# Pointwise convolution in 32x32 blocks on row-grouped partitions, residual moved per region

## Time and profile before

| | before |
|---|---|
| median of 3 runs | 2686.62 us (2686.29 to 2687.43) |
| the profiled execution's own time, its span | 2689.66 us, 2687.9 us |
| PE busy | 2438.7 us (91%) |
| DVE busy | 1284.2 us (48%) |
| ACT busy | 1144.5 us (43%) |
| queue q1 (SyncE), share of 16 DMA engines' span | 14.8%, 59.32 MB |
| conv part, where the change acts | about the first 910 us |

### The profile page before, as it was taken

The page is one execution under the profiler, slowest core; times in us unless marked ns, Lnnn a source line. Parts: engine busy times, 40 slices in busy tenths (PEclk is TensorE's granted clock), DMA queues, the critical chain, the costliest instruction groups (busy, mean ns, idle before and its releaser), DMA issues.

```text
span 2687.9 us, 49709 instructions
## 1 busy us (share of the span) xinstructions
PE 2438.7 (91%) x18518; PEld 1596.1 (59%) x18518; DVE 1284.2 (48%) x2922; ACT 1144.5 (43%) x1722; POOL 133.6 (5%) x236
## 2 busy tenths in 40 slices
PE   2999998999999794349999999999999999999999
PEld 1544535354554353337777777777777777777776
DVE  5333332423333125445555555555555555555554
ACT  0444453534444231045444454544445454544544
POOL 3000000000000000200000000000000000000000
PEclk9999999999999895569999999999999999999999
DMA  4434263524433200120000000000000000000000
GB/s 27 48 60 69 44 88 38 83 36 72 59 48 57 36 0 0 37 68 2 2 2 1 2 1 2 1 1 2 1 2 1 2 1 2 1 1 2 1 2 3
DMA packets 70722, 61.03 MB, mean 23 GB/s; under 512 B 42737, under 2 KB 50450, under 8 KB 70623
## 3 DMA queue, kind: packets, MB, share of 16 engines
q1 hardware_dynamic: 59800, 59.32, 14.8%
q10 hardware_dynamic: 10825, 0.31, 0.7%
HBM read 18.58 MB, written 2.41 MB: 8 GB/s over the span
## 4 chain that ended last, share of the span: by engine, by line
PE 47%; ACT 6%; issue 2%; DVE 1%; SPq 0%; DMA 0%; ACTq 0%; POOL 0%; POOLq 0%; DVEq 0%
PE psf L1359 12%; PE psf L1349 11%; PE psf L1392 9%; PE psf L1373 7%; PE psf L1384 3%; PE psf L1365 2%; ACT L1448 1%; ACT L1443 1%; ACT C L1440 1%; PE psf L1389 1%; PE psf L1398 1%; ACT HF L1448 1%; PE psf L1401 1%; DVE ZT L1544 1%; SPq L1259 0%
## 5 line engine op out<-in xcount | busy, mean ns | idle before, releaser
L1448 ACT ACTIVATE HF<-psf 128x768 f32<-128x768 f32 x512 | 387.1, 808 | 258.4 <-PE psf L1349 258.1
L1359 PE MATMUL psf<-HF,CT 128*64 128x384 f32 x2048 | 386.8, 499 | 0.3 <-DVE YT L1514 0.3
L1349 PE MATMUL psf<-R,FD 64*128 64x384 f32 x3072 | 339.5, 352 | 7.8 <-ACT HF L1448 7.8
L1392 PE MATMUL psf<-FW,YT 128*128 128x384 f32 (+1 forms) x1280 | 293.0, 358 | 1.8 <-DVE LT L1530 1.8
L1373 PE MATMUL psf<-FW,ZT 128*128 128x192 f32 x1536 | 291.9, 325 | 0.6 <-DVE ZT L1544 0.6
L1392 PEld LDWEIGHTS psf<-FW,YT 128*128 128x128 f32 (+1 forms) x1280 | 211.8, 189 | 135.2 <-issue 133.2
L1349 PEld LDWEIGHTS psf<-R,FD 64*128 64x128 f32 x3072 | 256.8, 185 | 53.0 <-issue 37.2
L1373 PEld LDWEIGHTS psf<-FW,ZT 128*128 128x128 f32 x1536 | 259.2, 189 | 2.7 <-issue 1.8
L1541 DVE COPY ZS<-psf 128x384 f32<-128x384 f32 x256 | 142.6, 557 | 238.1 <-PE psf L1359 236.7
L1505 DVE TENSOR_TENSOR R<-psf,R 128x384 fp32r<-128x384 f32 x256 | 142.8, 558 | 236.4 <-ACT R L1434 233.5
L1434 ACT ACTIVATE R<-psf 128x384 fp32r<-128x384 f32 x256 | 125.8, 491 | 296.1 <-PE psf L1392 296.1
(11 more groups left out here) (245 smaller groups left out, 2869.6 us busy)
## 6 DMA issues: line engine op xcount, KB each, us to landing
GQ<-G SPq DMA_DIRECT2D x196, 192.0 KB, 5.0
X<-in_x SPq DMA_DIRECT2D x42, 224.0 KB, 5.5
out_tokens<-fo SPq DMA_DIRECT2D x64, 36.8 KB
FW<-in_fw SPq DMA_DIRECT2D x1, 2304.0 KB, 15.8
X<-in_x SPq DMA_DIRECT2D x72, 14.0 KB, 5.3
C<-in_fw SPq DMA_DIRECT2D x2, 384.0 KB
HF<-in_fw SPq DMA_DIRECT2D x4, 192.0 KB
PH<-in_phi SPq DMA_DIRECT2D x1, 512.0 KB, 4.8
```

Source lines behind the costliest of these rows:

```text
L1349: ins = mm(ps[:, HB + 2 * c + img, 0:HH], D[IMG[img], e % 2, pd, P * c:P * c + P], R[IMG[img], e % 2, pr, cols], start=(n == 0), stop=(n = ...
L1359: ins = mm(ps[IMG[img], ZB, 0:HH], CT[:, i // 2 % 2, c, IMG[img]], HF[:, 2 * (i % 2) + c, img, :], start=(c == 0), stop=(c == 1))
L1392: ins = mm(b[:, 0:HH], YT[0:rows, s, py, :], W1[0:rows, pw, HH * i:HH * i + HH], start=(n == 0), stop=(n == 4))
L1448: act.activation(HF[:, 2 * (i % 2) + c, :, :], ps[:, HB + 2 * c:HB + 2 * c + 2, 0:HH], ACT.Gelu_apprx_tanh).then_inc(h_act, 1)
```

```diff
-        G = sb("G", [P, 3, GRID + 1, NREG])
-        GQ = sb("GQ", [P, 3, GRID, NREG])
+        G = sb("G", [P, GRID, HALF, 3, RS])
+        GQ = sb("GQ", [P, GRID + 1, 3 * NREG])
+        DQ = sb("DQ", [P, 2, 3, NREG])
 
...
+        LAST_PARTS = tuple((g, g + 1) for g in range(GRID))
+
+        def d_uses(gy, g):
+
+            return gy * (GRID // 2 + 1 - g % 2) + g // 2
+
+        def residual(g, t):
+
+            return GQ[:, g + 1, :].rearrange("p (b t x) -> p t b x", t=3, x=RS)[:, t]
...
+                for g in range(GRID):
+                    r = gy * GRID + g
+                    sp.wait_ge(dw_act, 3 * (r + 1))
+                    if g >= 2:
+                        sp.wait_ge(pw_mm, 3 * (r - 1))
+                    for q in range(4):
+                        sp.dma_start(DQ[32 * q:32 * q + 32, g % 2, :, :], D[q:P:4, g % 2, :, :]).then_inc(dq[g % 2], 16)
                 if gy < GRID - 1:
                     sp.wait_ge(x_split, (gy + 1) * CHUNKS)
                     rows(gy + 1)
-                for g in range(GRID):
-                    k = int(g >= GROUPS[1][0])
-                    if g == GROUPS[k][0]:
-                        wait(sp, c1_mm, 2 * (gy - 1) + k + 1)
-                    sp.wait_ge(g3, 3 * (gy * GRID + g + 1))
-                    for q in range(4):
-                        sp.dma_start(GQ[32 * q:32 * q + 32, :, g, :], G[q:P:4, :, final_slot(g), :]).then_inc(gq[k], 16)
             sp.wait_ge(wd_ok, REGIONS)
             load_attention_weights(sp.dma_start, a, Y1, next_loaded)
             sp.wait_ge(next_loaded, 16 * 4)
...
                     for t in range(3):
                         k = t // 2
-                        dst = G[:, t, 0:GRID, BC * RS * c:BC * RS * c + BC * RS].rearrange("p g (b x) -> p b g x", b=BC)
+                        dst = G[:, 0:GRID, BC * c:BC * c + BC, t, :].rearrange("p g b x -> p b g x")
                         src = ps[:, s + t, 0:BC * SIDE].rearrange("p (b g x) -> p b g x", b=BC, g=GRID)
                         act.activation(dst, src, ACT.Gelu, bias=b0v[:, k:k + 1]).then_inc(c0_act, 1)
+                    if c == CHUNKS - 1:
+                        act.wait_ge(c0_act, (gy + 1) * CHUNKS * 3)
+                        for (lo, hi), done in zip(LAST_PARTS, gx_last):
+                            for q in range(4):
+                                act.dma_start(GQ[32 * q:32 * q + 32, lo + 1, :],
+                                              G[q:P:4, lo, :, :, :].rearrange("p b t x -> p (b t x)")).then_inc(done, 16)
                     if c == 0 and gy:
...
...
                     for t in range(3):
                         act.wait_ge(pw_add, 3 * (gy * GRID + g) + t + 1)
                         if g:
-                            act.wait_ge(g3, 3 * (gy * GRID + g - 1) + t + 1)
-                        act.activation(G[:, t, final_slot(g), :].rearrange("p (k n) -> p n k", k=4),
-                                       G[:, t, g, :].rearrange("p (n k) -> p n k", k=4), ACT.Gelu).then_inc(g3, 1)
-
-                act.wait_ge(c0_act, (gy + 1) * 3 * CHUNKS)
+                            act.wait_ge(g3, 3 * (gy * GRID + g))
+                        src = residual(g, t).rearrange("p b (x k) -> p b x k", k=4)
+                        dst = GQ[:, g, NREG * t:NREG * t + NREG].rearrange("p (k b x) -> p b x k", k=4, b=HALF)
+                        act.activation(dst, src, ACT.Gelu).then_inc(g3, 1)
+
                 act.wait_ge(bias_ok, gy + 1)
                 for g in range(GRID):
                     r = gy * GRID + g
                     act.wait_ge(dw_mm, r + 1)
-                    if g >= 2:
-                        act.wait_ge(pw_mm, 3 * (r - 1))
+                    wait(act, dq[g % 2], 64 * d_uses(gy, g))
                     for t in range(3):
-                        act.activation(D[:, g % 2, t, :], ps[:, t, :], ACT.Gelu, bias=BD[:, t, g:g + 1]).then_inc(dw_act, 1)
-                    if g >= 1:
-                        last_gelu(g - 1)
-                last_gelu(GRID - 1)
+                        act.activation(D[:, g % 2, t, :], ps[:, (3 if g == 1 else 0) + t, :], ACT.Gelu,
+                                       bias=BD[:, t, g:g + 1]).then_inc(dw_act, 1)
+                    if g >= 3:
+                        last_gelu(g - 3)
+                for g in range(GRID - 3, GRID):
+                    last_gelu(g)
...
                 def add(g):
 
+                    for i, (lo, hi) in enumerate(LAST_PARTS):
+                        if lo == g:
+                            dve.wait_ge(gx_last[i], 64 * (gy + 1))
                     for t in range(3):
                         dve.wait_ge(pw_mm, gy * 21 + 3 * g + t + 1)
-                        v = G[:, t, g, :]
-                        dve.scalar_tensor_tensor(out=v, in0=ps[:, 3 + t, :], scalar=BP[:, t // 2, g:g + 1], in1=v,
-                                                 op0=ALU.add, op1=ALU.add).then_inc(pw_add, 1)
+                        v = residual(g, t)
+                        dve.scalar_tensor_tensor(out=v, in0=ps[:, 3 + t, :].rearrange("p (b x) -> p b x", x=RS),
+                                                 scalar=BP[:, t // 2, g:g + 1], in1=v, op0=ALU.add, op1=ALU.add).then_inc(pw_add, 1)
 
                 for c in range(2, CHUNKS):
                     split(gy, c)
...
+                depthwise_matrices(2)
                 for g in range(GRID):
-                    if g + 2 < GRID:
-                        depthwise_matrices(g + 2)
+                    if g + 3 < GRID:
+                        depthwise_matrices(g + 3)
                     add(g)
                     if g + 2 < GRID:
                         pointwise_matrices(g + 2)
...
             def depthwise(gy, g):
                 r = gy * GRID + g
                 pe.wait_ge(wd_ok, r + 1)
-                if g == 0:
+                if g < 2:
                     pe.wait_ge(c0_act, (gy + 1) * 3 * CHUNKS)
                 else:
-                    pe.wait_ge(dw_act, 3 * r)
+                    pe.wait_ge(dw_act, 3 * (r - 1) if g == 2 else 3 * r)
+                bank = 3 if g == 1 else 0
                 for kx in (1, 0, 2):
                     lo, hi = max(0, 1 - kx), min(RS, RS + 1 - kx)
                     for q in range(4):
                         of = slice(32 * q, 32 * q + 32)
                         for t in range(3):
                             to = 32 * ((q + TURN[t]) % 4)
-                            out = ps[to:to + 32, t, :].rearrange("p (b x) -> p b x", x=RS)[:, :, lo:hi]
-                            v = G[of, t, g, :].rearrange("p (b x) -> p b x", x=RS)[:, :, lo + kx - 1:hi + kx - 1]
-                            ins = mm(out, WD[of, g % 2, t // 2, kx, :], v, start=(kx == 1), stop=(kx == 2))
+                            out = ps[to:to + 32, bank + t, :].rearrange("p (b x) -> p b x", x=RS)[:, :, lo:hi]
+                            v = G[of, g, :, t, lo + kx - 1:hi + kx - 1]
+                            ins = mm(out, WD[of, g % 2, t, kx, :], v, start=(kx == 1), stop=(kx == 2))
                 ins.then_inc(dw_mm, 1)
 
             def pointwise(gy, g):
                 r = gy * GRID + g
                 pe.wait_ge(wp_ok, r + 1)
-                w = WP[:, g % 2, :]
-                d = D[:, g % 2]
-                other = (slice(64, P), slice(0, 64))
-                pe.wait_ge(dw_act, 3 * r + 3)
-                for t in range(2):
-                    wait(pe, pw_add, 3 * (r - 1) + t + 1)
-                    mm(ps[:, 3 + t, :], w[:, 448 * t:448 * t + P], d[:, t, :], start=True, stop=False)
+                if g == 0:
+                    pe.wait_ge(dw_act, 3 * (r + 2))
                 wait(pe, pw_add, 3 * r)
-                mm(ps[:, 5, :], w[:, 320:448], d[:, 2, :], start=True, stop=False)
-                for t in range(2):
-                    mm(ps[:, 3 + t, :], w[other[t], 192:320], d[other[t], 2, :], start=False, stop=True).then_inc(pw_mm, 1)
-                mm(ps[0:64, 5, :], w[:, P:192], d[:, 0, :], start=False, stop=True)
-                mm(ps[64:P, 5, :], w[:, 576:640], d[:, 1, :], start=False, stop=True).then_inc(pw_mm, 1)
+                pe.wait_ge(dq[g % 2], 64 * (d_uses(gy, g) + 1))
+
+                def blocks(src, to, w, start, stop):
+                    for q in range(4):
+                        m, of = slice(32 * q, 32 * q + 32), 32 * ((q + to) % 4)
+                        ins = mm(ps[of:of + 32, 3 + to, :], WP[m, g % 2, w, :], DQ[m, g % 2, src, :], start=start, stop=stop)
+                    return ins
+
+                blocks(2, 2, 6, True, False)
+                blocks(0, 0, 0, True, False)
+                blocks(1, 1, 1, True, False)
+                blocks(0, 2, 4, False, False)
+                blocks(2, 0, 2, False, True).then_inc(pw_mm, 1)
+                blocks(2, 1, 3, False, True).then_inc(pw_mm, 1)
+                blocks(1, 2, 5, False, True).then_inc(pw_mm, 1)
 
             def strided_conv(gy, k):
                 lo, hi = GROUPS[k]
...
```

(191 more changed lines are left out.)

## The result

| | before | after |
|---|---|---|
| median | 2686.45 us | 2814.24 us (2810.95 to 2817.39) |
| ratio | 1 | 1.0478 (1.0464 to 1.0493) |
| the profiled execution's own time, its span | 2689.66 us, 2687.9 us | 2817.39 us, 2815.7 us |
| PE busy | 2438.7 us | 2347.7 us |
| end of the conv part (last third convolution starts) | 908.8 us | 1039.8 us |

The changed kernel is 4.8% slower, though TensorE is busy 91 us less. All of it lies in the conv part: its end moves by 131 us, 18.7 us for each of the seven rows, and the part behind it is 3 us shorter. The first convolution of a row takes what it took.

What follows compares the result with a forecast made beforehand. DMA bytes bound each row: 74 us for 11 MB, 78 us with the last pointwise, against 57.3 us. Between 20 us longer and 5 us with faster runs, about 14 us times seven rows, 98 us, gave 2785 us, range 2690 to 2855 us.

Steps and rivals of the forecast that it cites:

- the TensorE saving: In the seven regions of a row: a region costs about 5.9 us of TensorE, against 7.87 us before.
- the DMA sum: From first convolution's end to last addition: 11 MB at 149 GB/s need 74 us; last transfer lands at 74 to 76 us.
- longer runs are not faster: In the residual's regrouping by DMA: 6 KB runs taken as little faster than 2 KB ones, an estimate.
- the point: Whole kernel: the single forecast of 2785 us, from about 14 us longer per row times seven rows, 98 us.
- issue and first transfer overlap with the DMA time: At a row's start: 17 us of ScalarE issue and a 5.0 us transfer overlap with the DMA time.
- the time of the stretch before: Per row in the kernel before: 53.6 us of regions plus a 3.7 us wait, 57.3 us, against 78 us after.
- the hedge on the run length: Per row: about 14 us longer, taken between 20 us at 149 GB/s and 5 us if 6 KB runs move near 270 GB/s.

## Why the prediction was right, and what it mis-sized

**The main cause.** The change puts twice the bytes into one stretch of each row: the residual and the depthwise result, 5.5 MB each, must both be regrouped by DMA between the end of the row's first convolution and its last addition, and with a queue of work the 16 DMA engines moved about 150 GB/s. That is 74 us of DMA for a stretch that took 58.7 us in the third row, and it took 80.0 us there. With half of the residual moved earlier, while the first convolution still ran, the kernel took 2720.39 us in place of 2814.24 us, with as many transfers issued by ScalarE at the same place. That 94 us of 128 us came back shows that the residual's transfers in the stretch cost the time. That run also cut the runs from 6 KB to 3 KB, so it does not by itself tell the number of bytes from the length of their runs; that the 2 KB runs of the kernel before, too, stood at 149 GB/s with the engines full speaks for the bytes.

**Right: the TensorE saving is real but hidden.** The prediction put a region at about 5.9 us in place of 7.87 us of TensorE (its own bound, 3.10 us for each half, adds up to 6.2 us); where nothing waited, it measured 5.60 us. The kernel still lost time, since TensorE stands still at the start of a row: in the third row 13.66 us for a depthwise GELU that stands behind ScalarE's issue, then 16.49 us for the first transfer of the depthwise result. With the residual cut to an eighth in six of the seven rows and issued by GpSimd, the kernel took 2654.72 us, 1.1% under the kernel before; that run leaves part of the residual out, so it shows what the shorter regions are worth once bytes and issue are away, and is no usable kernel.

**Right, its closeness in part luck: the DMA sum.** 11 MB at the rate read from the trace of before gave 74 us and a last transfer at 74 to 76 us; the last pointwise matmul, which waits for a transfer, started at 75.9 us. But the DMA engines were full only up to the first pointwise matmul, 42.0 us in, and 84% busy in the 33.9 us from there to the last one. That second span was 34.3, 34.3 and 35.4 us in the three runs with part of the residual out of the stretch, so it went at about the pace of the regions (six of 5.60 us make 33.6 us), and the residual cost time by holding back the first transfer of the depthwise result. That the late start and the regions' pace together end where the sum of the bytes does is chance.

**Right: longer runs are not faster, yet the point gave that half a chance.** The prediction called 6 KB runs little faster than 2 KB ones, then took about 14 us per row, 98 us in all, between 20 us at 149 GB/s and 5 us at 270 GB/s (the middle of the two is 12.5 us). The residual alone, in 6 KB runs, ran at about 150 GB/s. So 14 us per row was too low; the 20 us without faster runs were nearer to the 18.7 us measured.

**Right: issue and first transfer overlap with the DMA time.** ScalarE issued its 28 transfers in 18.92 us (17 us forecast); the first transfers of the depthwise result took 20.2 us to land beside the residual, not the 5.0 us put down for one. The prediction said that neither would add to the sum. With the issue moved to GpSimd and the bytes unchanged, the first depthwise GELU came 14.3 us earlier in the row and the kernel took 2825.83 us: nothing gained. The Trainium skill ("DMA: Bandwidth & Descriptors", "Issuing engines are not separate DMA queues") says that DMAs share the same 16 engines whichever engine starts them, and that spreading them over several engines saves issue time only. This run agrees: the DMA engines were 96 to 98% busy at 143 to 144 GB/s.

**Wrong: the time of the stretch before.** The prediction counted 53.6 us from a window that began at the row's second depthwise convolution, and compared it with a new time counted from the first. In the third row the first depthwise matmul starts at 341.36 us and the strided convolution at 400.09 us, so the stretch was 58.7 us, and with the 3.7 us wait in the strided part 62.4 us, not 57.3 us. Without faster runs the row would then have been 78 - 62.4 = 15.6 us longer. The third row was 17.4 us longer, as the regions took 80.0 us rather than 78 us, and the seven rows 18.7 us each. This step leaned upward, the hedge on the run length leaned downward, and the two partly cancelled in the 98 us forecast against 128 us measured: that the forecast came as near as it did is in part luck.

**Not forecast: how much of the loss a second limit would keep.** Once about 3 MB per row are out of the stretch, ScalarE's issue takes over as the limit of its start: cutting the residual to an eighth in six rows gave 2734.24 us, no better than moving half of it early in all seven, and only moving the issue to GpSimd as well gave another 80 us.

What stays open is why both run lengths stop near 150 GB/s; no run here changed the partitions or the direction of a transfer, and none sent the whole residual inside the stretch in shorter runs.

## What to carry to other kernels

Before a faster form of a matmul is bought with a new layout, add up all bytes that the layout sends through DMA inside the stretch that it shortens, and divide by the rate at which the trace shows the engines full; here a saving on TensorE below that time did not show. Moving half of the residual into a stretch where the DMA engines idle (here, the first convolution) was worth 94 us, while issuing it from GpSimd in place of ScalarE was worth nothing until most of its bytes were gone and 80 us after. Count both sides of a comparison from the same instruction.

## What the runs showed of the hardware

- SBUF to SBUF, with the engines full, 6 KB runs moved no faster than 2 KB ones: 143 to 153 GB/s in windows of 5 us with the residual alone, and 155 to 157 GB/s with both queues in use, against 149 GB/s. A second queue added little to a full set of engines.
- The busy share of the DMA engines is not in proportion to the bytes. With the residual and the depthwise result queued together, both in 6 KB runs, 157 GB/s passed at a share of 1.03; with the depthwise result alone, handed over region by region, 137 GB/s passed at 0.64; with half of the residual moved earlier, 152 GB/s passed at 0.41 in the stretch in which its other half, in 3 KB runs, was moved. So the share says little of how many more bytes would fit. The first two, in windows of the changed kernel:

```profile
411.00:416.00 5.00, 0.00 (x0) 0.00 (x0) 0.00 (x0) 0.00 (x0) 0.00 (x0) 0.50 1.03 157
431.00:436.00 5.00, 5.00 (x130) 3.42 (x108) 3.04 (x12) 4.14 (x7) 0.00 (x0) 1.00 0.64 137
```

- A transfer of 192 KB took 5.0 us to land in the kernel before, where the regions' traffic was 80 GB/s, and 20.2 us in the changed kernel beside a queue of 28 others, although it was on another queue.
- After TensorE had waited 13.66 us in the changed kernel, the same 72 depthwise records took 4.57 us, not 3.09 us. The granted clock was 0.50 of full speed in the idle part, the 1.2 GHz level:

```profile
391.00:396.00 5.00, 0.00 (x0) 0.00 (x0) 0.00 (x0) 0.00 (x0) 0.00 (x0) 0.50 1.05 153
```
